# Reordering the start of attention and the hand-over to the experts in an attention + mixture-of-experts kernel

**Profile.** How to read it: one execution, slowest core, us unless ns; L and a number is a source line. 1 busy time by engine, 2 the same in 40 slices (tenths; PEclk the granted TensorE clock), 3 DMA queues, 4 the chain that set the end, 5 groups by cost and what they waited for, 6 DMA issues and landing times.

```text
span 312.6 us, 8198 instructions
## 1 busy us (share of the span) xinstructions
PE 253.1 (81%) x3225; PEld 212.4 (68%) x3225; DVE 170.5 (55%) x434; ACT 81.4 (26%) x179; POOL 154.3 (49%) x171
## 2 busy tenths in 40 slices
PE   0399768995989986967989999999999999998000
PEld 0259334654478776856879989999999999997000
DVE  7993874452335687762364445454544454544094
ACT  4533523221222001100323243242333333341000
POOL 4837527777777777200035446463464635545300
PEclk9999998998699999997899999999999999999655
DMA  5995688969798878586967677786877879761398
GB/s 179 412 374 102 137 172 186 225 161 205 180 218 222 192 198 220 163 276 161 93 172 258 222 247 251 257 254 215 274 239 247 264 231 289 224 200 44 127 380 323
DMA packets 90197, 68.76 MB, mean 220 GB/s; under 512 B 65216, under 2 KB 74944, under 8 KB 90160
## 3 DMA queue, kind: packets, MB, share of 16 engines
q1 hardware_dynamic: 75648, 54.88, 62.6%
q0 software_dynamic: 4320, 9.15, 8.3%
q10 hardware_dynamic: 10192, 4.21, 5.6%
HBM read 43.61 MB, written 24.61 MB: 218 GB/s over the span
## 4 chain that ended last, share of the span: by engine, by line
PE 59%; DMA 13%; DVE 9%; SPq 6%; ACTq 5%; issue 4%; ACT 2%; POOL 1%; POOLq 0%; DVEq 0%
PE ps L989 19%; PE ps L998 19%; PE ps L875 5%; PE ps L860 5%; PE ps L893 4%; ACTq L484 4%; DMA vb<-ybuf 3%; DMA o_heads<-on 3%; DMA stage<-slots 3%; PE ps L849 2%; PE ps L979 2%; DMA qkv<-stage 2%; SPq L286 2%; DMA vb<-qkv 1%; ACT stage L461 1%
## 5 line engine op out<-in xcount | busy, mean ns | idle before, releaser
L441 POOL DMA_INDIRECT ybuf<-ex,dst_of x71 | 68.0, 957 | 96.4 <-DVE ex L815 82.3
L417 POOL DMA_INDIRECT slots<-xrow,slot x64 | 61.6, 963 | 24.7 <-issue 19.2
L989 PE MATMUL ps<-dif,wb 128*128 128x256 f32 (+1 forms) x320 | 70.6, 364 | 1.8 <-DVE xrow L787 1.2
L998 PE MATMUL ps<-wb,xrow 128*128 128x128 f32 x568 | 69.8, 275 | 0.0
L998 PEld LDWEIGHTS ps<-wb,xrow 128*128 128x128 f32 x568 | 66.6, 192 | 0.7
L989 PEld LDWEIGHTS ps<-dif,wb 128*128 128x128 f32 x320 | 54.5, 194 | 8.4 <-issue 2.1
L556 ACT ACTIVATE xrow<-ps,wb 128x256 f32<-128x256 f32 (+1 forms) x80 | 31.7, 447 | 83.6 <-PE ps L989 83.6
L787 DVE TENSOR_SCALAR xrow<-ps,wb 128x256 f32<-128x256 f32 (+1 forms) x80 | 32.6, 450 | 32.1 <-PE ps L989 32.1
L893 PE MATMUL ps<-vb,etz 128*32 128x72 f32 x1024 | 34.2, 302 | 5.4 <-DVE etz L739 2.8
L893 PEld LDWEIGHTS ps<-vb,etz 128*32 128x32 f32 x1024 | 31.8, 127 | 9.7 <-DVE etz L739 6.9
L875 PE MATMUL ps<-qk 64*32 64x128 f32 x1024 | 32.7, 394 | 4.5 <-ACT stage L464 3.1
(11 more groups left out here) (124 smaller groups left out, 196.4 us busy)
## 6 DMA issues: line engine op xcount, KB each, us to landing
wb<-in_wpack SPq DMA_DIRECT2D x40, 578.0 KB, 4.2
slots<-xg SPq DMA_DIRECT2D x1, 4795.0 KB, 20.6
qkv<-stage SPq DMA_DIRECT2D x17, 256.0 KB
qk<-qkv SPq DMA_DIRECT2D x64, 64.0 KB
vb<-ybuf SPq DMA_DIRECT2D x8, 512.0 KB, 6.8
xg<-slots SPq DMA_DIRECT2D x31, 128.0 KB, 4.2
xt<-in_x SPq DMA_DIRECT2D x4, 512.0 KB, 6.8
vb<-qkv ACTq DMA_DIRECT2D x64, 32.0 KB
```

The costliest lines, as they stand in the source:

```text
L417: pool.indirect_dma_start(out=slots, out_offset=bass.IndirectOffsetOnAxis(ap=slot[:, k, t:t + 1], axis=0), in_=xrow[:, t, :], in_offset=No ...
L441: pool.indirect_dma_start(out=ybuf, out_offset=bass.IndirectOffsetOnAxis(ap=dst_of[:, at + n:at + n + 1], axis=0), in_=ys[:, u % RING, n, ...
L989: mm(p_h[j][:, 0:n], wb[:, r, w1_at + j * P:w1_at + (j + 1) * P], xgT[:, r, 0:n], start=True, stop=True).then_inc(h_mm, 1)
L998: last = mm(p_y[u % 2][:, n * DM:(n + 1) * DM], hT[:, r, j, n * P:(n + 1) * P], wb[:, r, w2_at + j * DM:w2_at + (j + 1) * DM], start=(j == ...
```

**Timings so far.**

| | before |
|---|---|
| time, median of 3 runs (lowest, highest) | 312.88 us (310.16 to 315.38) |
| profiled execution: time, span | 314.31 us, 312.6 us |
| TensorE busy, share of the span | 253.1 us, 81% |
| VectorE, ScalarE, GpSimd busy | 170.5, 81.4, 154.3 us |
| DMA share from 40 to 55, 55 to 70, 70 to 80 us | 0.87, 0.82, 0.91 |
| TensorE busy from 150 to 195, 215 to 290 us | 43.80 of 45.00, 72.92 of 75.00 us |
| chain of waits: TensorE, DMA, VectorE, SP's and ScalarE's issues | 59%, 13%, 9%, 6%, 5% |

**Computes.**

```python
def _L0_attn_ref(x, Wq, Wk, Wv, Wfc):
    Q = (x @ Wq.T).reshape(b, s, h, hd)          # 16 heads of 8; K and V alike
    scores = jnp.einsum('bshd,bstd->bsht', Q, K) / math.sqrt(hd)   # between the heads of one token
    attn = jax.nn.softmax(scores, axis=-1)
    out = jnp.einsum('bsht,bstd->bshd', attn, V).reshape(b, s, dm)
    return out @ Wfc.T

def _L0_ffn_ref(x, W1, b1, W2, b2, Wg, bg):      # 8 experts, hidden width 512
    gate_scores = jax.nn.softmax(jnp.einsum('btc,ce->bte', x, Wg) + bg, axis=-1)
    h = jax.nn.relu(jnp.einsum('btc,ech->bteh', x, W1) + b1)
    expert_out = jnp.einsum('bteh,ehc->btec', h, W2) + b2
    topk_scores, topk_idx = jax.lax.top_k(gate_scores, 2)
    top_probs = jax.nn.softmax(topk_scores, axis=-1)
    sel = jnp.take_along_axis(expert_out, topk_idx[..., None], axis=2)
    return jnp.sum(sel * top_probs[..., None], axis=2)

xn = _layernorm(x, axis=-1)
x = x + _L0_attn_ref(xn, ...) + _L0_ffn_ref(xn, ...)
```

**Modification.** On TensorE and ScalarE, the three projections of chunk 1 and their copies go between the transposes and gate logits of later chunks, and the following projections move up. Chunk 0's value loads go behind the staging copies of chunk 3, and the second half of them behind the first exponential. On SP, the first two slot loads and the load of the metadata go ahead of the store and gather of chunk 6's head outputs, and on VectorE the work on the metadata goes behind hidden tile 1. TensorE projects chunk 5's heads ahead of the last weighing of values. The nine single-block tiles are tiles 7, 11, ..., 39 in place of 3, 7, ..., 35, so that the last tile is a single block.

```diff
         def blocks(u):
-            if u % RING == RING - 1 and u // RING < SINGLE_TILES:
-                return PAIR_BLOCKS + u // RING, 1
-            return SH * (u - min(u // RING, SINGLE_TILES)), SH
+            n = u // RING - (NU // RING - SINGLE_TILES)
+            if u % RING == RING - 1 and n >= 0:
+                return PAIR_BLOCKS + n, 1
+            return SH * (u - max(n, 0)), SH
...
             for u in range(RING):
                 load_weights(u)
+            sp.wait_ge(routed, 16 * TOP * NT)
+            load_slots(0)
+            sp.dma_start(metas, slots_v[:, :, DM:ROW]).then_inc(metas_in, 16)
+            load_slots(1)
             write_outputs(NC - 2)
             gather_outputs(NC - 2)
-            sp.wait_ge(routed, 16 * TOP * NT)
-            load_slots(0)
-            load_slots(1)
-            sp.dma_start(metas, slots_v[:, :, DM:ROW]).then_inc(metas_in, 16)
             load_slots(2)
...
             for c in range(2, NC):
                 transposed_tokens(c)
-            stage_head(1, 0)
+                if 3 < c < 7:
+                    stage_head(1, c - 4)
+            write_values(1)
+            stage_head(2, 0)
             act.wait_ge(gexp_in, 1)
             nc.scalar.activation(c2, g1, ACT.Exp).then_inc(gexp, 1)
-            stage_head(1, 1)
-            stage_head(1, 2)
+            stage_head(2, 1)
+            stage_head(2, 2)
             act.wait_ge(gexp_in, 2)
             nc.scalar.activation(gm[:, 5, :], gm[:, 2, :], ACT.Exp).then_inc(gexp, 1)
-            write_values(1)
-            stage_head(2, 0)
-            stage_head(2, 1)
+            write_values(2)
+            stage_head(3, 0)
+            stage_head(3, 1)
...
-            stage_head(2, 2)
-            write_values(2)
+            stage_head(3, 2)
+            write_values(3)
             act.wait_ge(vb_zero[0], 1)
             load_values(0, range(0, 4))
-            stage_heads(3)
-            write_values(3)
+            exps(0, 0)
             load_values(0, range(4, REGIONS))
-            exps(0, 0)
             stage_heads(AHEAD)
...
             hidden(0)
-            slot_weights()
-            dve.wait_ge(dst_ready, 1)
-            add_attention(NC - 2)
             for u in range(1, NU):
                 hidden(u)
+                if u == 1:
+                    slot_weights()
+                    dve.wait_ge(dst_ready, 1)
                 outputs(u - 1)
+                if u == 1:
+                    add_attention(NC - 2)
...
                 gate_logits(c - 1)
+                if c < 6:
+                    project(1, c - 3)
             gate_logits(NC - 1)
-            project_all(1)
-            project(2, 0)
-            project(2, 1)
+            project_all(2)
+            project(3, 0)
+            project(3, 1)
             sum_choices()
-            project(2, 2)
+            project(3, 2)
             count_choices()
-            project_all(3)
...
+                if m == NC - 1:
+                    project_heads(m - 2)
                 weigh_values(m)
...
-                if m > 1:
+                if 1 < m < NC - 1:
                     project_heads(m - 2)
```

**Outcome.** Run time went up by 2.2%.

| | before | after |
|---|---|---|
| time, median (lowest, highest) | 313.51 us (310.16 to 315.38), 4 runs | 319.42 us (318.87 to 319.71), 4 runs |
| ratio to before, 95% interval | | 1.0223 [1.0138, 1.0307] |
| profiled execution: time, span | 314.31 us, 312.6 us | 319.36 us, 317.6 us |
| four expert weights: first issue | 132.58 us | 136.00 us |
| hidden tile 2 on TensorE: start | 158.21 us | 163.57 us |

The account below looks back on a forecast made before the run. It took waits through TensorE, ScalarE's copies and DMA issues to bound the start, sync-queue order the hand-over, TensorE work the expert stage; 312.9 + 1.5 (start) - 1.5 (hand-over) - 0.4 (last tile) = 312.5 us, range 308.0 to 316.5.

Parts of the forecast that it names:

- The first copy of chunk 4 at 53.3 us: Start of attention, ScalarE: the copy, behind the first exponential and value loads, begins at 53.3 us, 2.9 later than before.
- VectorE's gate chain: Start of attention: three projections ahead of the last gate logits make this chain come about 2.7 us later.
- the first maxima: Start of attention, VectorE: with 1.80 us of idle time ahead of them before, they start about 0.9 us later.
- I take half of the delay as made up later: +1.5 us: Start of attention: of the 2.9 us delay of chunk 4's copy, half is recovered later, leaving +1.5 us.
- The hand-over, forecast at -1.5 us: Attention to experts, 130 to 160 us: chunk 6's store waits behind metadata, yet hidden tile 2 starts earlier, -1.5 us.
- The strongest way to the other side: Start and hand-over: store not held up by metadata, hidden tile 2 5.8 us earlier, start's delay fully made up: 306.7 us.
- Chunk 5's heads projected earlier, for nothing: Hand-over, TensorE: projecting these heads earlier gives nothing while TensorE waits there for chunk 6's gathered heads.
- the last tile a single block, 0.4 us: End of the kernel: a single block as last tile saves part of one scatter, about 0.4 us by estimate.

Follow-up runs that it names:

- start of the change alone: Kernel before with only the change's projections, copies and value loads on TensorE and ScalarE, hand-over and tile order as before: 317.36 us, ratio 1.0188.
- hand-over alone changed: Kernel before with slot loads and metadata ahead of chunk 6's store, VectorE's metadata work behind hidden tile 1, chunk 5's heads projected earlier: 315.69 us, ratio 1.0094.

**Why the prediction was wrong.**

312.5 us was forecast, no change in effect, and the changed kernel took 319.42 us, where the kernel before took 313.51. The main cause of the slower time is the order of two DMA queues: on the sync queue the metadata load stands ahead of the store of chunk 6's heads, and on ScalarE's queue half of chunk 0's value loads stand behind an exponential that waits for VectorE. With both orders put back and all else left as changed, the kernel took 313.20 us beside 313.36 for the kernel before (ratio 1.0027, interval 0.9973 to 1.0081), so the rest of the change neither costs nor gains anything that the times show. With the store alone put back ahead, it took 314.78 us beside 312.71 (1.0096, 1.0053 to 1.0139), against 1.0223 (1.0138 to 1.0307) for the whole change. So the sync queue's order costs by itself. What is left points to the order on ScalarE's queue, the only other difference from the kernel with both put back; but the intervals of these two kernels overlap, so its share isn't settled by the times.

**The first copy of chunk 4 at 53.3 us: right.** It was worked out from VectorE's later gate chain, the exponential and the value loads (these terms add up to 53.2), and came at 53.43. VectorE's gate chain, its row of small operations on the gate logits, was forecast 2.7 us later and began 2.6 later (33.34, and 30.72 before); the first maxima were forecast 0.9 us later and came 0.85 later.

**"I take half of the delay as made up later: +1.5 us": this step failed.** It was argued from busy DMA engines, without a row that showed slack, and nothing was made up on the way to the second exponential: the delay of 3.0 us at the copy was 4.9 us at the second exponential, since TensorE, idle for 6.8 us, then ran the next projections in 2.07 us in place of 1.12, and 3.4 us of it were left when the expert weights were issued. With the start of the change alone the kernel took 317.36 us beside 312.71 (ratio 1.0188, interval 1.0087 to 1.0288), that is 2.7 to 9.0 us in place of 1.5. Putting the value loads ahead of the exponential in the changed kernel brought the copy back to 50.74 us and the weights to 133.84; the time of 317.02 us beside 312.71 (1.0144, 1.0052 to 1.0236) doesn't settle by itself what that is worth. The exchange of exponential and value loads isn't the whole of the start's loss: made alone in the kernel before, where the gate chain has no projections ahead of it, it took 314.68 us beside 313.36, a ratio of 1.0025 [0.9991, 1.0060]. How the loss divides between the exchange and the rest of the start, with its later gate chain, stays open.

**The hand-over, forecast at -1.5 us: this step failed too, in two terms.** The prediction had the store waiting behind the metadata, and TensorE waiting for the gathered heads, which is what happened; the sizes were too small. With the hand-over alone changed, the store went out at 148.16 us, inside the forecast 145 to 149. But from there to the gathered heads it took 5.9 us (154.08 - 148.16) in place of "some 4", and from the heads to hidden tile 2 (the first matrix product of the third expert tile) 6.3 us (160.42 - 154.08) in place of 5.4, the projection of the heads taking 2.08 us (1.06 before) and hidden tile 1 2.63 us (1.97 before), with a granted clock of 0.70 from 152 to 157 us. Hidden tile 2 started at 160.42, where 154.5 to 158.5 was forecast and 158.21 was before; 0.7 us of this is that the weights were issued later. The kernel took 315.69 us beside 312.71, ratio 1.0094 [1.0051, 1.0136]. So the wait ahead of hidden tile 2 that the change removes (1.20 us, for VectorE, which had waited for the metadata) was smaller than the wait for the heads that it adds ahead of hidden tile 1 (3.44 us). In all three profiles with the metadata ahead of the store, hidden tile 2 starts 27.1 to 28.2 us after the first weight issue, in all five with the store ahead, 24.1 to 26.1 us.

**The strongest way to the other side** held that the metadata doesn't hold up the store and that the start's delay is made up in full, and gave 306.7 us. It was wrong in both: the slot load behind the metadata took 9.52 us to issue, the store stood behind that load, and 3.4 us of the start's delay were left when the weights were issued.

**Chunk 5's heads projected earlier, for nothing; the last tile a single block, 0.4 us.** TensorE waited 1.18 us ahead of the moved projection, and no run took either change alone. The last scatter started 2.9 us after TensorE's last matmul, 3.3 before: 0.4 us in one pair of profiles, as forecast.

Put together from the two profiled executions: +3.4 at the start, +1.9 at the hand-over, -0.4 at the tail, +5.0 us with rounding, against the forecast +1.5, -1.5 and -0.4.

Of the sync queue the Trainium skill, in "DMA: Bandwidth & Descriptors", section "Issuing engines are not separate DMA queues", says that the time to initiate a DMA is usually small relative to the DMA itself. That holds for the slot loads of the changed kernel as a whole (0.44 us to issue and 5.4 us to landing, in the median), and not for the one that stands behind the metadata (8.7 to 9.5 us to issue a load of 128 KB, in the three kernels with the metadata ahead of the store); the measurement decides.

**What to carry to other kernels.**

A queue's order is a promise for all that stands behind an entry: before a load is pulled ahead, ask what in the same queue TensorE needs next, and count how long the entry holds the queue's issuing (9.52 us here), not how long it takes to issue itself (0.98 us). On an engine that computes and issues DMAs, issue what is ready before the instruction that has to wait, as ScalarE's 8.2 us of idle time could have held the 3.2 us of value loads. A delay is "made up later" only if a row shows the slack that takes it up.

**What the runs showed of the hardware.**

The metadata load is 319.5 KB in pieces of 36 bytes (9 floats of each of 71 x 128 rows). In the DMA view of the changed kernel from 130 to 160 us (slices of 0.75 us; busy tenths of the engines, then GB/s), the engines are 90% busy or more for some 5 us from 145.75 us on, while they move 103 falling to 32 GB/s, and 195 to 402 in the 8 us before. What they move in these seven slices adds up to some 320 KB by estimate, about the size of the metadata:

```profile
DMA  0226026689799798999999999999279008999212
GB/s 9 94 104 246 22 68 147 125 185 137 271 377 264 249 195 325 362 382 402 356 212 103 70 57 73 52 55 32 9 182 343 0 3 186 174 216 391 79 22 70
```

The issue of the next DMA on that queue ends with this stretch, at 151.20 us.

TensorE's pauses cost more than their length, as the granted clock fell to the lower level behind them: after 6.76 us of idle time two projections took 2.07 us each in place of 1.12 (granted clock 0.50 from 55 to 60 us), and after 3.63 us hidden tile 1 took 3.56 us in place of 1.9 (0.66 from 157 to 162 us). The kernel before has such stretches too, with 0.66 from 45 to 50 us, behind 3.07 us of idle time. The Trainium skill, in "TensorE: Matmul & The Clock Gate", section "What's actually happening", calls the throttled state the default one, which activity releases; the traces agree in that the clock fell behind these pauses and was back at 1.00 from 70 to 80 us, with TensorE 92% busy. The clock also varies where nothing was changed: with the hand-over alone changed, the stretch from 20 to 40 us, whose code is that of before, ran at 0.74 in place of 1.00, and the gate logits' first use on VectorE came at 32.23 in place of 30.72 us. A single profile can be off by such an amount, so what the experiments are said to cost rests on the timed ratios.
